# A four-layer graph network on one core: adjacency requested ahead of the weights, first batch split by halves, two more loop passes at each end written out, engine orders changed

### What is the reference?

```python
# before each layer: h = relu(layernorm(x)); after it: x = x + layer(h)
# L0: A = adj + I; d = sum(A, -1) ** -0.5
out = einsum('nm,bmc->bnc', d[:, None] * A * d[None, :], h); out = einsum('bnc,oc->bno', out, W) + b
# L1 (attention, mask adj > 0)
h1 = h @ w; e = leaky_relu((h1 @ a_src)[:, :, None] + (h1 @ a_dst)[:, None, :], 0.2)
out = softmax(where(mask, e, -inf)) @ h1
# L2
res = (h @ w_i)[:, :, None] + (h @ w_j)[:, None, :] + adj * w_r + g_b
out = (res @ h) @ weight + bias
# L3: x_k = adj @ x_{k-1}, three orders, for adj twice; stacked with h (7 slices)
out = einsum('bnik,iok->bno', x_all, weight_1)
```

### Which lines change?

SyncE requests all eight adjacency tiles and both first batches, and then the nine weight loads. The setup, a loop over the tiles before, is written out in every engine's `fill`: ScalarE's row sums and its copies are separate steps, and six or seven sums come early. VectorE prepares the weights behind the third `at_lo` and ahead of the fourth. Batch 0 is normalised in two halves, and each half is rounded and split on VectorE (`first_split`), where GpSimd made the lower half before. Batch 0's first propagation waits for four `at_lo` tiles and the first half alone, and the transpose of W0 stands behind three quarters of that propagation. The rounded identity has a semaphore of its own, made before the weights are waited for no more. The passes are cut elsewhere: the loop now runs three passes (t = 2, 3, 4) and a pass begins at what was its later part; what lay in t = 0, 1 and in the last passes is written out in `fill` and `drain`, with orders of their own, on all engines. Within a pass some steps trade places with their neighbours, and the banks of `h1_0` and `hT0` change: all three h1 products use bank 0, both hT transposes bank 1. Most `wait` calls with a known positive value become plain `wait_ge`. No arithmetic is added or removed.

```diff
@@ -34,20 +34,27 @@
 STAGES = 3
 
 
-FILL_STEPS = [("L0p0", 0), ("L0p1", 0), ("L0w0", 0), ("L0w1", 0), ("L0p0", 1), ("L0p1", 1), ("hT0", 0), ("hT1", 0),
-              ("L0w0", 1), ("h1_0", 0), ("h1_1", 0)]
-
-SIDE_STEPS = [("L0w1", 1), ("D0", 0), ("h1_2", 0), ("D1", 0), ("L2p0", -2), ("L2p1", -2), ("L2w0", -2), ("L2w1", -2),
-              ("hT0", 1), ("hT1", 1), ("BT0", -1), ("L0p0", 2), ("BT1", -1), ("L0p1", 2), ("L0w0", 2), ("h1_0", 1),
-              ("h1_1", 1)]
-DRAIN_STEPS = [("D0", 7), ("h1_2", 7), ("D1", 7), ("L2p0", 5), ("L2w0", 5), ("L2p1", 5), ("L2w1", 5), ("BT0", 6),
-               ("BT1", 6), ("L2p0", 6), ("L2w0", 6), ("L2p1", 6), ("L2w1", 6), ("BT0", 7), ("BT1", 7), ("L2p0", 7),
-               ("L2w0", 7), ("L2p1", 7), ("L2w1", 7)]
+FILL_STEPS = [("L0p0", 0), ("L0p1", 0), ("L0w0", 0), ("L0w1", 0), ("L0p0", 1), ("L0p1", 1), ("L0w0", 1), ("hT0", 0),
+              ("hT1", 0), ("h1_0", 0), ("L0w1", 1), ("h1_1", 0), ("h1_2", 0), ("D0", 0), ("D1", 0), ("hT0", 1),
+              ("hT1", 1), ("L0p0", 2), ("L0w0", 2), ("L0p1", 2), ("h1_0", 1), ("L0w1", 2), ("h1_1", 1), ("D0", 1),
+              ("h1_2", 1), ("D1", 1), ("BT0", 0), ("hT0", 2), ("L0p0", 3), ("hT1", 2), ("h1_0", 2), ("BT1", 0),
+              ("L0p1", 3), ("L0w0", 3), ("h1_1", 2), ("L0w1", 3), ("h1_2", 2), ("D0", 2), ("D1", 2), ("L2p0", 0),
+              ("L2p1", 0), ("L2w0", 0), ("L2w1", 0), ("hT0", 3)]
+
+SIDE_STEPS = [("BT0", -1), ("L0p0", 2), ("hT1", 1), ("L0w0", 2), ("BT1", -1), ("L0p1", 2), ("h1_0", 1), ("h1_1", 1),
...
+               ("D1", 7), ("L2p0", 5), ("L2w0", 5), ("L2p1", 5), ("L2w1", 5), ("BT0", 6), ("BT1", 6), ("L2p0", 6),
+               ("L2w0", 6), ("L2p1", 6), ("BT0", 7), ("L2w1", 6), ("BT1", 7), ("L2p0", 7), ("L2w0", 7), ("L2p1", 7),
+               ("L2w1", 7)]
 SIDE_BANK = {"BT0": 1, "BT1": 0, "D0": 1, "D1": 0, "L0p0": 0, "L0p1": 1, "L0w0": 0, "L0w1": 1, "L2p0": 1, "L2p1": 0,
-             "L2w0": 1, "L2w1": 0, "h1_0": 1, "h1_1": 0, "h1_2": 0, "hT0": 0, "hT1": 1}
+             "L2w0": 1, "L2w1": 0, "h1_0": 0, "h1_1": 0, "h1_2": 0, "hT0": 1, "hT1": 1}
 H1_TILES = (range(0, 3), range(3, 6), range(6, 8))
 LAST = B + 1
-LOOP_FROM, LOOP_TO = 2, B - 4
+LOOP_FROM, LOOP_TO = 2, B - 3
 
 
 def ring_order():
@@ -83,8 +90,8 @@
 
 def side_fills():
 
-    order = FILL_STEPS + [(step, t + offset) for t in range(B - 1) for step, offset in SIDE_STEPS
-                          if 0 <= t + offset < B] + DRAIN_STEPS
+    order = FILL_STEPS + [(step, t + offset) for t in range(LOOP_FROM, LOOP_TO)
+                          for step, offset in SIDE_STEPS] + DRAIN_STEPS
     fills, counts = {}, [0, 0]
     for step, b in order:
...
@@ -355,21 +363,20 @@
                 sp.dma_start(a_nat[:, i, :], adj[i * P:(i + 1) * P, :]).then_inc(adj_in[i], 16)
                 if i == 1:
                     sp.dma_start(xc[:, :, :], x[0].rearrange("(k p) c -> p k c", p=P)).then_inc(x_in, 16)
-                if i == HT - 1:
-                    for dst, src in ((w_stage[:, 0, :], W0), (w_stage[:, 1, :], w1), (w2[:, :], W2),
-                                     (w_stage[:, 2, :], a_src.partition_broadcast(P)),
-                                     (w_stage[:, 3, :], a_dst.partition_broadcast(P)),
-                                     (b0_row[:, :], b0.partition_broadcast(P)),
-                                     (bias2_row[:, :], bias2.partition_broadcast(P)),
-                                     (gw_row[:, :], g_w.partition_broadcast(P)),
-                                     (gb_col, g_b.partition_broadcast(P))):
-                        sp.dma_start(dst, src).then_inc(w_in, 16)
             sp.dma_start(x_1, x[1].rearrange("(k p) c -> p k c", p=P)).then_inc(x_1_in, 16)
+            for dst, src in ((w_stage[:, 0, :], W0), (w_stage[:, 1, :], w1), (w2[:, :], W2),
+                             (w_stage[:, 2, :], a_src.partition_broadcast(P)),
+                             (w_stage[:, 3, :], a_dst.partition_broadcast(P)),
+                             (b0_row[:, :], b0.partition_broadcast(P)),
+                             (bias2_row[:, :], bias2.partition_broadcast(P)),
+                             (gw_row[:, :], g_w.partition_broadcast(P)),
+                             (gb_col, g_b.partition_broadcast(P))):
+                sp.dma_start(dst, src).then_inc(w_in, 16)
 
...
             @for_batches
             def bias_xc(b):
-                wait(pool, h_ready[0], b + 1)
+                if known(b) and b == 0:
+                    pool.wait_ge(w_in, 9 * 16)
+                pool.wait_ge(h_ready[0], b + 1)
                 nc.gpsimd.tensor_tensor(x_of(b)[:, :, :], x_of(b)[:, :, :],
                                         b0_row[:, :].unsqueeze(1).broadcast_to([P, T, C]),
                                         ALU.add).then_inc(xc_biased, 1)
...
             def fill():
 
                 coefficients(0, 0)
-                g_low(0)
+                coefficients(1, 0)
                 bias_xc(0)
-                coefficients(1, 0)
                 g_low(1)
                 bias_xc(1)
...
             def iteration(t):
-                h1_low(t + 1)
-                bias_xc(t + 3)
-                coefficients(t, 2)
-                u2_low(t)
-                coefficients(t + 3, 1)
-                coefficients(t + 4, 0)
-                bias_xb(t)
-                g_low(t + 4)
+                h1_low(t - 1)
+                bias_xc(t + 1)
+                coefficients(t - 2, 2)
+                u2_low(t - 2)
+                coefficients(t + 1, 1)
+                bias_xb(t - 2)
+                coefficients(t + 2, 0)
+                g_low(t + 2)
...
         @block.scalar
         def _(act):
-            for i in range(T):
+            def sum_rows(i):
                 act.wait_ge(adj_in[i], 16)
 
                 if i >= 2:
                     act.wait_ge(rows_summed, i - 1)
                 nc.scalar.activation((d_row, d2_row)[i % 2][:, :], a_nat[:, i, :], ACT.Identity,
                                      accum_out=d_raw[:, i:i + 1]).then_inc(rows_summed, 1)
+
+            def adjacency_high(i):
                 act.wait_ge(at_tr, i + 1)
                 nc.scalar.activation(at_hi[:, :, i * P:(i + 1) * P],
                                      tr[i % 2][:, :].rearrange("p (k i) -> p k i", i=P),
                                      ACT.Copy).then_inc(at_hi_done, 1)
-            act.wait_ge(w0_tr, 1)
-            nc.scalar.activation(w0t[:, :], misc[:, 0:C], ACT.Copy).then_inc(w0_done, 1)
+
+            def copy_w0():
+                act.wait_ge(w0_tr, 1)
+                nc.scalar.activation(w0t[:, :], misc[:, 0:C], ACT.Copy).then_inc(w0_done, 1)
+
+            def first_norm(h):
+
+                act.wait_ge(ln_step[0], LN_STEPS[0])
+                for k in range(h * HT, (h + 1) * HT):
+                    last = nc.scalar.activation(hn[:, k, :], xc[:, k, :], ACT.Relu,
+                                                bias=nb[0][:, k:k + 1], scale=rstd[0][:, k:k + 1])
...
             def fill():
 
-                apply_norm(0, 0)
+                sum_rows(0)
+                sum_rows(1)
+                adjacency_high(0)
+                adjacency_high(1)
+                sum_rows(2)
+                sum_rows(3)
+                sum_rows(4)
+                sum_rows(5)
+                sum_rows(6)
+                adjacency_high(2)
+                sum_rows(7)
+                adjacency_high(3)
+                first_norm(0)
+                adjacency_high(4)
+                adjacency_high(5)
+                adjacency_high(6)
+                first_norm(1)
+                adjacency_high(7)
                 evacuate(0, "L0p", 0, ot0)
+                copy_w0()
                 apply_norm(1, 0)
                 evacuate(0, "L0p", 1, ot0)
+                apply_norm(0, 1)
                 evacuate(1, "L0p", 0, ot0)
-                apply_norm(0, 1)
                 evacuate(1, "L0p", 1, ot0)
...
@@ -917,11 +1102,12 @@
                 nc.vector.memset(moments[:, :], 0.0).then_inc(w_ready, 1)
 
                 nc.vector.memset(pick[:, :, :], 1.0).then_inc(w_ready, 1)
-                dve.wait_ge(w_ready, 8)
+                dve.wait_ge(w_ready, 7)
                 for k in (1, 2, 4, 5):
                     nc.vector.memset(pick[:, 0, k:k + 1], 0.0).then_inc(w_ready, 1)
                 for k in (0, 3):
                     nc.vector.tensor_copy(pick[:, 1, k:k + 1], gb_col).then_inc(w_ready, 1)
...
+            def round_identity():
+                dve.wait_ge(ident_done, 2)
+                nc.vector.tensor_copy(ident_r[:, :], ident[:, :]).then_inc(ident_r_done, 1)
+
+            def make_mask(i):
                 dve.wait_ge(adj_in[i], 16)
                 nc.vector.tensor_scalar(mask[:, i, :], a_nat[:, i, :], 0.0, MASKED, ALU.is_le,
                                         ALU.mult).then_inc(mask_done, 1)
+
+            def adjacency_low(i):
                 dve.wait_ge(at_hi_done, i + 1)
```

(308 more changed lines are left out.)

626 lines of the change are left out of this document (417 added, 209 removed), and 2 rows, old and new, of the table DRAIN_STEPS.

### What does the profiler show before the change?

The page is one execution under the profiler, slowest core; times in us unless marked ns, Lnnn a source line. Parts: engine busy times, 40 slices in busy tenths (PEclk is TensorE's granted clock), DMA queues, the critical chain, the costliest instruction groups (busy, mean ns, idle before and its releaser), DMA issues. The chain is left out here.

```text
span 838.9 us, 12322 instructions
## 1 busy us (share of the span) xinstructions
PE 770.2 (92%) x4249; PEld 662.2 (79%) x4249; DVE 496.4 (59%) x1360; ACT 393.4 (47%) x800; POOL 254.4 (30%) x384
## 2 busy tenths in 40 slices
PE   4594879999999999999799697999999999999998
PEld 4474679988998889988679575888888888888886
DVE  4424786879988889798978648622324443222211
ACT  5434757765767667676665357611313442111100
POOL 2452432665635746444311345100101110000000
PEclk7599898999999999999999899999999999999999
DMA  7010020100111011100101030030000010000011
GB/s 271 8 51 26 1 76 0 52 29 23 51 50 51 7 45 51 51 26 1 51 1 73 4 127 22 1 126 1 1 0 14 26 38 26 0 1 1 0 51 51
DMA packets 24023, 31.13 MB, mean 37 GB/s; under 512 B 1312, under 2 KB 18720, under 8 KB 23968
## 3 DMA queue, kind: packets, MB, share of 16 engines
q1 hardware_dynamic: 23968, 30.41, 10.5%
HBM read 17.83 MB, written 12.58 MB: 36 GB/s over the span
## 5 line engine op out<-in xcount | busy, mean ns | idle before, releaser
L1561 PE MATMUL tr<-uu_hi,at_lo 128*128 128x512 f32 x384 | 149.8, 390 | 0.2 <-DVE uu_lo L1134 0.2
L1561 PE MATMUL tr<-uu_lo,at_hi 128*128 128x512 f32 x384 | 149.4, 389 | 0.0
L1561 PE MATMUL tr<-uu_hi,at_hi 128*128 128x512 f32 x384 | 149.4, 389 | 0.0
L989 DVE SCALAR_TENSOR_TENSOR tm<-d_row,s_col 128x1024 f32<-128x1024 f32 x64 | 95.3, 1507 | 5.2 <-PE tr L1340 3.0
L728 ACT ACTIVATE uu_hi<-v 128x512 fp32r<-128x512 f32 x32 | 20.2, 631 | 153.1 <-DVE v L1147 153.1
L1561 PEld LDWEIGHTS tr<-uu_hi,at_lo 128*128 128x128 f32 x384 | 72.1, 188 | 15.2 <-issue 0.3
L1147 DVE TENSOR_TENSOR v<-tr,v 128x512 f32<-128x512 f32 x32 | 22.1, 691 | 104.5 <-PE tr L1561 104.5
L1561 PEld LDWEIGHTS tr<-uu_hi,at_hi 128*128 128x128 f32 x384 | 72.1, 188 | 14.9
L1561 PEld LDWEIGHTS tr<-uu_lo,at_hi 128*128 128x128 f32 x384 | 72.1, 188 | 14.8
L663 ACT ACTIVATE tm<-tm,dm 128x1024 f32<-128x1024 f32 x64 | 73.3, 1146 | 15.8 <-DVE dm L998 13.5
L1340 PE MATMUL tr<-ident,tm 128*128 128x128 f32 x512 | 69.1, 283 | 11.6 <-DVE pt_lo L1008 8.8
(11 more groups left out here) (156 smaller groups left out, 1708.9 us busy)
## 6 DMA issues: line engine op xcount, KB each, us to landing
a_nat<-in_adj SPq DMA_DIRECT2D x8, 512.0 KB, 7.9
x_scratch<-xa SPq DMA_DIRECT2D x8, 512.0 KB, 4.7
xb<-x_scratch SPq DMA_DIRECT2D x8, 512.0 KB, 3.4
x_scratch<-xb SPq DMA_DIRECT2D x8, 512.0 KB, 2.6
xg<-x_scratch SPq DMA_DIRECT2D x8, 512.0 KB, 5.2
out<-xg SPq DMA_DIRECT2D x16, 256.0 KB, 2.3
xc<-in_x SPq DMA_DIRECT2D x7, 512.0 KB, 3.9
tm<-in_x SPq DMA_DIRECT2D x1, 512.0 KB, 9.4
```

Source lines behind the costliest of these rows:

```text
L989: nc.vector.scalar_tensor_tensor(out=tm[:, i % 4, :], in0=d_row[:, :], scalar=s_col[:, i:i + 1], in1=d2_row[:, :], op0=ALU.add, op1=ALU.ma ...
L1561: last = nc.tensor.matmul(ring[n % 4][:, :], w[:, j, i * P:(i + 1) * P], m[:, j, :], start=(j == 0 and w is at_lo), stop=(j == T - 1 and m ...
```

### How long did it take before?

| | before |
|---|---|
| time, median of 3 runs | 842.71 us (841.91 to 843.13) |
| the profiled execution's own time | 841.07 us |
| span of the profile | 838.9 us |
| mean granted TensorE clock | 0.963 of full speed |
| PE (TensorE) busy | 770.2 us, 92% |
| DVE (VectorE) busy | 496.4 us, 59% |
| ACT (ScalarE) busy | 393.4 us, 47% |
| POOL (GpSimd) busy | 254.4 us, 30% |
| moved by DMA in the first fortieth of the span | 271 GB/s |

### What did the forecast say?

TensorE, busy 92% of the span, sets the pace, with gains at the batch phase's ends. 842.7 - 9 (start) - 6 (fill) - 3 (drain) + 2 (loop) was given as 822.7, plus 6 given back, 829 us; range 820 to 838 us.

### Faster or slower?

The edit cost 1.5% of the run time.

The changed kernel takes 855.12 us (median of 4 runs, 854.35 to 857.09) beside 842.92 us (841.91 to 843.55): 1.015 times as long, 95% interval 1.0134 to 1.0165. The forecast was 829 us and faster. The profiled execution has a span of 855.3 us (838.9 us before), TensorE busy 779.8 us (770.2) and idle 75.5 us (68.7): of the 16.4 us, 9.6 us are busy time at the same 4,249 matmuls, and 6.8 us are idle. The spans lie further apart than the medians (12.2 us), since the profiled execution after took 857.09 us, the longest of its four, and that before took 841.07 us.

A forecast was written before the change was run, and what follows sets the result against it.

The forecast's parts named there:

- The loop: In each loop pass, all three h1 products share one bank and may briefly wait for its evacuation: 2 us lost.
- The strongest way to the other side: Loop: new orders and bank sharing cost 5 us in each of three passes, early start eaten: 858 us; slower 0.06.
- The start: Start of the batch phase: with adj requested first, the first propagation starts at 25 to 26 us, 9 us sooner.
- The start carried to the end: Behind the start: some early gain returns as longer waits, VectorE being nearly full; 6 us allowed for that.
- The fill: From 60 to 140 us, TensorE idles 20.3 us; propagation placed between waits for normalised rows takes back 6 us.
- The drain: From 460 to 520 us, TensorE idles 12.7 us; another order barely shortens the last score tiles' chain: 3 us back.
- The sum: Whole kernel: 842.7 - 9 - 6 - 3 + 2, given as 822.7 us, then 829 us with 6 us allowed.
- the 6 us given back: Behind the start: allowance for early gain lost to longer waits, VectorE busy 19.48 of 20 us at 160 us.

### Why was the prediction wrong?

The main cause of the slower time is a relay of waits in the hardware loop, made by three moved steps. In the changed loop ScalarE reads the moments (sums for layer 2, from which hw_row and the bias `bias_xb` follow) behind layer 1's normalisation; GpSimd makes layer 0's coefficients, without which layer 0's rows can't be normalised, behind that bias; and VectorE takes layer 0's statistics late. Putting these three back, and nothing else, brought the changed kernel from 855.12 to 838.66 us, 16.5 us, below the 842.80 us of the kernel before; made alone in the kernel before, the same moves took it from 842.43 to 859.33 us.

- **The loop, forecast as 2 us lost in all: the step that failed.** The prediction priced only the shared bank of the h1 products. The new order inside the pass got no term, and no reason for that. The three steps of the loop lost 21.5 us (182.2 us beside 160.6 us between the stores of batches 0 and 3); with the three moves undone and the bank still shared, 2.2 us (162.8 us). So the price for the bank was right in size. What was not read is the slack of the other engines' lists. Before the change GpSimd had layer 0's coefficients ready at 232.20 us, 5.5 us before ScalarE used them (237.74 us), and behind that there was no slack: the rounded rows' lower half (g_lo) was ready at 245.14 us, and TensorE's propagation began at 245.37 us. The change used up the 5.5 us, and TensorE waited 2.3 us in each pass for g_lo and 1.5 us for the moments. A diff that puts a step which waits for TensorE (`bias_xb`, through hw_row) ahead of a step on which TensorE will wait (`coefficients` of layer 0) can be read for this without a run.
- **The strongest way to the other side** was named as 5 us in each of three passes, the early start eaten, and 858 us. The place was right and the time near (855.12 us), the latter partly by luck: the three steps lost 7.2 us each against the kernel before, and the early start and the new fill were not all eaten (8.0 us up to batch 0's store). Its reason, VectorE and TensorE both full and the bank shared, was not: with the bank still shared and VectorE as busy (47.05 us in a pass both times), a pass fell from 61.61 to 54.60 us once the three moves were undone.
- **The clock.** In the longest pass half of the loss is no wait: busy time rose from 52.48 to 56.56 us, as the late propagation ran its first matmuls at 1.2 GHz (0.50 granted from 307.36 to 312.60 us); in the pass ahead of it 2.4 of 6.7 us. The prediction had no term for it. With only the wait for the moments removed, the wait for g_lo stayed 2.3 us and the clock 0.94 to 0.97; with that wait down to 0.5 us the pass is at 1.00.
- **The start, forecast as 9 us: mis-sized, 4.1 us.** The request order worked: the scale d_col starts at 18.77 instead of 26.07 us. The prediction let the transposes be held by the weights, landing at about 18 us; the weights reached VectorE at 21.81 us, as their first request was held 6.23 us behind the large ones, and that is 3.8 of the 4.9 us missed. With the weights prepared later, the first propagation started at the same time (29.91 beside 29.95 us), but in an execution whose last row sum came 1.8 us later; the next limit is ScalarE's list, with the fifth at_hi at 22.59 us behind a normalisation.
- **The start carried to the end: failed, as far as seen.** Behind it stands a wait for batch 1's normalised rows, which ended at 84.11 us before and at 84.36 us after; by then nothing of the 4 us was left.
- **The fill, forecast as 6 us:** TensorE idled 5.3 us less from 60 to 140 us (14.9 beside 20.3 us), as expected, and batch 0's last store came 8.0 us sooner. Part of this hung on the moved bias: with the three moves undone that store came 4.3 us sooner (180.56 us), behind a new wait of 3.3 us for it. The whole kernel then keeps 4.1 us of gain.
- **The drain, forecast as 3 us back:** from batch 3's store to the end 2.9 us were lost (496.3 beside 493.4 us); with the three moves undone 0.2 us (493.6 us). So it gave nothing, and the chain of the last batch stands: a wait of 5.2 us instead of 6.4 us.
- **The sum was added up wrong.** 842.7 - 9 - 6 - 3 + 2 is 826.7 and not 822.7 us, and with the 6 us given back 832.7 and not 829 us. That is 4 us of the 26 us by which the forecast missed.

The same three moves cost 7.0 us in a pass of the changed kernel (61.61 beside 54.60 us) and 2.2 to 2.4 us in one of the kernel before. The traces show where the difference arises, and no run tests it: two small steps of GpSimd in the relay take 0.96 and 1.12 us in the changed loop, beside two large steps of VectorE, and 0.20 us each in the kernel before with the moves; with that g_lo comes 1.7 us later, TensorE waits, and the clock falls. TensorE's propagation, moved up behind the attention, comes only 0.4 us sooner. Why the old order of the whole loop, in the changed kernel, has passes of 55.0 to 57.7 us (843.53 us) stays open.

### What carries over to other kernels?

When a diff reorders a loop in which TensorE is full, look at the lists of the engines that feed it: follow each tile on which TensorE waits back through the engines, take from the trace at each hand-over how long the tile was ready before it was used, and see whether a moved step now stands between. The slack need not lie at TensorE: here it was 0.2 us there and 5.5 us two engines earlier. To find when a tile is first used, take the first matmul that reads it. A step that itself waits for TensorE, put ahead of one that feeds TensorE, on the same in-order engine, ties two far parts of a pass into one chain, and the wait costs a second time if the clock falls behind it. A gain at the start counts only past the next wait that is set by another chain: compare the time at which that wait ends, not its length. And before two profiles are compared at the start, line them up at the arrival of the data: between two executions it differed by 1.8 us here.

### What did the runs show of the hardware?

- The first weight request behind ten requests of 512 KB kept SyncE's queue for 6.23 us, where the later ones took 0.43 us. The timeline of the changed kernel:

```profile
6.91 6.23 SPq L374 DMA_DIRECT2D tm<-in_L_gnn_W  x1
13.18 0.43 SPq L374 DMA_DIRECT2D tm<-in_L_gnn_w  x1
```

  In the kernel before, the last four adjacency requests, behind the nine small ones, took 5.21 us together, and the nine small ones 0.43 to 0.47 us each. So here the requests put last were late by more than their own place: the last weight reached VectorE at 21.81 us. What holds the queue isn't shown.
- A VectorE step took 3.37 us instead of 1.22 us while a GpSimd subtraction ran, in the changed loop:

```profile
304.94 3.37 DVE L1194 CUSTOM_DVE_ANT_0 tm<-mask,tm 128x1024 f32<-128x1024 bf16 x1
```

  The subtraction (g_lo) ran from 304.00 to 307.23 us: 307.23 - 304.94 + 1.22 = 3.51 us, near what was measured. The Trainium skill, page "SBUF — State Buffer", section "SBUF: two separate sides", says that the two engines share a pair of ports as an exclusive lock, which the one that comes second waits for in full; the trace agrees. It fits the other way round too: the two small steps of GpSimd that took 0.96 and 1.12 us instead of 0.20 us end at 298.51 and 299.71 us, and two large VectorE steps beside them run from 297.17 to 299.64 us. Over the span VectorE has 14.0 us more busy time than before (510.4 beside 496.4 us): 21.3 us more in the 64 steps of the kind shown (99.1 beside 77.8 us), 9.9 us less in the 64 ahead of them (85.4 beside 95.3 us). How much of it is this lock wasn't measured. The kernel with the three moves undone has the same 510.4 us and is faster than before, so VectorE's own extra time cost nothing; GpSimd's lay on the path.
